# Down products of expert pairs, two pairs in one go every second step

### What does this kernel compute?

```python
def _L0_ffn_ref(x, router_w, router_b, gate_w, up_w, down_w, shared_gate_w, shared_up_w, shared_down_w):
    I, E, K, SCALE = 192, 32, 4, 1.8
    xf = x.reshape(-1, 256)
    top_vals, top_idx = jax.lax.top_k(xf @ router_w.T + router_b, K)
    rw = jax.nn.softmax(top_vals, axis=-1) * SCALE
    combine = jnp.einsum('tke,tk->te', jax.nn.one_hot(top_idx, E), rw)
    g = jax.nn.silu(jnp.einsum('th,eih->tei', xf, gate_w))
    u = jnp.einsum('th,eih->tei', xf, up_w)
    routed = jnp.einsum('tei,ehi,te->th', g * u, down_w, combine)
    sg = jax.nn.silu(xf @ shared_gate_w.T)
    shared = (sg * (xf @ shared_up_w.T)) @ shared_down_w.T
    return routed + shared
...
xn = _layernorm(x, axis=-1)
x = x + _L0_attn_ref(xn, ...) + _L0_ffn_ref(xn, ...)
```

### What does the change do?

The down products of pairs s-2 and s-1 are made together at the end of every even step s from 2 to 14; pairs 14 and 15 stay alone. All four 128-row products come first, then all four 64-row ones. The two pairs take the two halves of each PSUM bank, and only the first pair's product has `start=True`. The hidden activations get a third pair of buffers, VectorE copies four results in a row after all four are closed, and the order of results has four pair results together.

```diff
--- before.py
+++ after.py
@@ -125,12 +125,20 @@
     return seq
 
 
+def downs_at(s):
+
+    if s >= PAIRS - 1:
+        return (s - 1,)
+    return (s - 2, s - 1) if s > 0 and s % 2 == 0 else ()
+
+
 def result_order():
 
     seq = []
     for s in range(1, PAIRS + 1):
-        pair, o = [("P", 2 * s - 2), ("P", 2 * s - 1)], [("O", O_BASE.index(s - 2))] if s - 2 in O_BASE else []
-        seq += o + pair
+        seq += [("O", O_BASE.index(s - 2))] if s - 2 in O_BASE else []
+        for p in downs_at(s):
+            seq += [("P", 2 * p), ("P", 2 * p + 1)]
     return seq
 
 
@@ -273,13 +281,13 @@
         ysb = y_mem[:, :].rearrange("p (a b) -> p a b", a=YRING)
         mask_half = y_mem[:, 0:NT * E].bitcast(BF16).rearrange("p (t k e) -> p t k e", t=NT, k=TOPK // 2)
         prod = y_mem[:, 0:NA * E].rearrange("p (a b) -> p a b", a=NA)
-        h_mem = sb("h_mem", [P, 12 * P + 2 * I + 2 * P])
+        h_mem = sb("h_mem", [P, 15 * P + 3 * P])
         blk_hot = xb_mem[:, 0:NA * NB // 2].bitcast(BF16).rearrange("p (a b) -> p a b", a=NA)
         blk_code = h_mem[:, 0:NA * NB].bitcast(BF16).rearrange("p (a b) -> p a b", a=NA)
         silA = h_mem[:, 0:2 * P].rearrange("p (a b) -> p a b", a=2)
         silC = h_mem[:, 2 * P:4 * P].rearrange("p (a b) -> p a b", a=2)
-        hA = h_mem[:, 4 * P:8 * P].rearrange("p (a b) -> p a b", a=4)
-        hC = h_mem[:, 8 * P:10 * P].rearrange("p (a b) -> p a b", a=2)
+        hA = [h_mem[:, i * P:(i + 1) * P] for i in (4, 5, 6, 7, 15, 16)]
+        hC = [h_mem[:, i * P:(i + 1) * P] for i in (8, 9, 17)]
         silO = h_mem[:, 12 * P:12 * P + I]
         hO = h_mem[:, 12 * P + I:12 * P + 2 * I]
         hTO = h_mem[:, 10 * P:12 * P]
@@ -449,7 +457,8 @@
 
         def down_bank(p, j):
 
-            return ps_dn[j][:, 0:D] if p < PAIRS - 1 else ps_sd[1][j][:, 0:D]
+            half = p % 2 if p < PAIRS - 2 else 0
+            return ps_dn[j][:, half * D:(half + 1) * D] if p < PAIRS - 1 else ps_sd[1][j][:, 0:D]
 
         def x_done(k):
 
@@ -1155,16 +1164,16 @@
 
                 dve.wait_ge(sil_sb, 2 * (n + 1))
                 gu, p, c = ps_gu[n % 2], n // 2, slice(2 * P, 3 * P)
-                need(dve, dn_ps, 2 * (p - 1))
-                nc.vector.tensor_tensor(hA[:, n % 4, :], silA[:, n % 2, :], gu[:, P:2 * P], ALU.mult).then_inc(h_sb, 1)
+                need(dve, dn_ps, 2 * (p - 2))
+                nc.vector.tensor_tensor(hA[n % 6], silA[:, n % 2, :], gu[:, P:2 * P], ALU.mult).then_inc(h_sb, 1)
                 half = slice(0, I2) if n % 2 == 0 else slice(I2, P)
-                nc.vector.tensor_tensor(hC[half, p % 2, :], silC[0:I2, n % 2, :], gu[0:I2, c], ALU.mult).then_inc(h_sb, 1)
+                nc.vector.tensor_tensor(hC[p % 3][half, :], silC[0:I2, n % 2, :], gu[0:I2, c], ALU.mult).then_inc(h_sb, 1)
 
             def take_result(k, ps):
 
                 w = k % YRING
                 need(dve, sent[w], 16 * (k // YRING))
-                nc.vector.tensor_copy(ysb[:, w, :], ps[:, 0:D]).then_inc(ys_sb, 1)
+                nc.vector.tensor_copy(ysb[:, w, :], ps).then_inc(ys_sb, 1)
 
             def multiply_overflow(signal):
                 nc.vector.tensor_tensor(hO[:, 0:P], silO[:, 0:P], ps_og[:, P:2 * P], ALU.mult).then_inc(signal, 1)
@@ -1172,13 +1181,14 @@
 
             def results(s):
 
-                for j in range(2):
-                    dve.wait_ge(dn_ps, 2 * s + j + 1)
-                    take_result(Y_AT["P", 2 * s + j], down_bank(s, j))
+                for p in downs_at(s):
+                    for j in range(2):
+                        dve.wait_ge(dn_ps, 2 * s - 1 + j if s == PAIRS else 2 * s)
+                        take_result(Y_AT["P", 2 * p + j], down_bank(p, j))
 
             def overflow_result(j):
                 dve.wait_ge(od_ps, j + 1)
-                take_result(Y_AT["O", j], ps_og)
+                take_result(Y_AT["O", j], ps_og[:, 0:D])
 
             def expert_step(s):
                 if s < PAIRS:
@@ -1193,7 +1203,7 @@
                 if s == 2:
                     add_residual(NT - 1)
                 if s == PAIRS - 1:
-                    results(s - 1)
+                    results(s)
                 if s < PAIRS:
                     multiply_unit(2 * s + 1)
                 if s == 1:
@@ -1203,8 +1213,8 @@
                 if s - 1 in O_BASE:
                     dve.wait_ge(osil_sb, 2 * (O_BASE.index(s - 1) + 1))
                     multiply_overflow(oh_sb)
-                if 1 <= s and s != PAIRS - 1:
-                    results(s - 1)
+                if s != PAIRS - 1:
+                    results(s)
 
             for t in range(NT):
                 for r in range(HG // 2):
@@ -1570,20 +1580,22 @@
                                                 start=(g == 0), stop=(g == KT - 1))
                 last.then_inc(gu_ps, 1)
 
-            def down(p):
-
-                pe.wait_ge(h_sb, 4 * p + 4)
-                if p >= 1:
-                    pe.wait_ge(ys_sb, Y_AT["P", 2 * p - 1] + 1)
-                w = pair_weights(p)
-                w2 = w.rearrange("p (j c) -> p j c", j=2)[:, :, XW:EW]
-                for j in range(2):
-                    nc.tensor.matmul(ps_dn[j][:, 0:D], hA[:, 2 * (p % 2) + j, :], w[:, j * EW + KT * MB:j * EW + XW],
-                                     start=True, stop=False)
-                for j in range(2):
-                    rows = slice(j * I2, (j + 1) * I2)
-                    nc.tensor.matmul(ps_dn[j][:, 0:D], hC[rows, p % 2, :], w2[rows],
-                                     start=False, stop=True).then_inc(dn_ps, 1)
+            def down(pairs):
+
+                pe.wait_ge(h_sb, 4 * pairs[-1] + 4)
+                if pairs[0] >= 1:
+                    pe.wait_ge(ys_sb, Y_AT["P", 2 * pairs[0] - 1] + 1)
+                for p in pairs:
+                    w = pair_weights(p)
+                    for j in range(2):
+                        nc.tensor.matmul(down_bank(p, j), hA[2 * (p % 3) + j], w[:, j * EW + KT * MB:j * EW + XW],
+                                         start=p == pairs[0], stop=False, skip_group_check=True)
+                for p in pairs:
+                    w2 = pair_weights(p).rearrange("p (j c) -> p j c", j=2)[:, :, XW:EW]
+                    for j in range(2):
+                        rows = slice(j * I2, (j + 1) * I2)
+                        nc.tensor.matmul(down_bank(p, j), hC[p % 3][rows, :], w2[rows],
+                                         start=False, stop=True, skip_group_check=True).then_inc(dn_ps, 1)
 
             def down_one(p, j):
 
@@ -1591,9 +1603,9 @@
                 pe.wait_ge(ys_sb, Y_AT["O", STATIC_O - 1] + 1)
                 w, rows = pair_weights(p), slice(j * I2, (j + 1) * I2)
                 w2 = w.rearrange("p (j c) -> p j c", j=2)[:, :, XW:EW]
-                nc.tensor.matmul(ps_sd[1][j][:, 0:D], hA[:, 2 * (p % 2) + j, :], w[:, j * EW + KT * MB:j * EW + XW],
+                nc.tensor.matmul(ps_sd[1][j][:, 0:D], hA[2 * (p % 3) + j], w[:, j * EW + KT * MB:j * EW + XW],
                                  start=True, stop=False)
-                nc.tensor.matmul(ps_sd[1][j][:, 0:D], hC[rows, p % 2, :], w2[rows],
+                nc.tensor.matmul(ps_sd[1][j][:, 0:D], hC[p % 3][rows, :], w2[rows],
                                  start=False, stop=True).then_inc(dn_ps, 1)
 
             def overflow_gate_up():
@@ -1664,7 +1676,7 @@
                 if s in O_BASE and s - 2 not in O_BASE:
                     overflow_tokens(O_BASE.index(s))
                 if s == PAIRS - 1:
-                    down(s - 1)
+                    down(downs_at(s))
                 if s < PAIRS:
                     gate_up(2 * s + 1)
                 if s == 0:
@@ -1677,8 +1689,8 @@
                     overflow_tokens(O_BASE.index(s))
                 if s - 1 in O_BASE:
                     gate_up_overflow(O_BASE.index(s - 1))
-                if 1 <= s < PAIRS - 1:
-                    down(s - 1)
+                if s < PAIRS - 1 and downs_at(s):
+                    down(downs_at(s))
                 if s == PAIRS:
                     down_one(s - 1, 0)
                     down_one(s - 1, 1)
```

### What did one profiled run look like?

The page is one execution under the profiler, slowest core; times in us unless marked ns, Lnnn a source line. Parts: engine busy times, 40 slices in busy tenths (PEclk is TensorE's granted clock), DMA queues, the critical chain, the costliest instruction groups (busy, mean ns, idle before and its releaser), DMA issues.

```text
span 200.6 us, 4582 instructions
## 1 busy us (share of the span) xinstructions
PE 192.6 (96%) x1590; PEld 142.8 (71%) x1590; DVE 117.0 (58%) x359; ACT 96.7 (48%) x242; POOL 111.9 (56%) x156
## 2 busy tenths in 40 slices
PE   8998999999998899999999999999999999999994
PEld 2666766777566767788888668787867786687763
DVE  3477889898897867674342422433342243426894
ACT  2146238455789343653348547634924931123500
POOL 4124056615979378777777777777777623630000
PEclk9999999999999999999999999999999999999999
DMA  4995999997000039999966534224432425229943
GB/s 128 313 363 197 340 421 433 425 433 327 5 0 0 5 79 388 385 351 378 372 221 178 216 103 142 89 95 132 125 97 87 137 72 206 75 78 333 417 169 131
DMA packets 14999, 42.36 MB, mean 211 GB/s; under 512 B 2677, under 2 KB 6138, under 8 KB 14336
## 3 DMA queue, kind: packets, MB, share of 16 engines
q1 hardware_dynamic: 11376, 33.08, 44.6%
q0 software_dynamic: 3456, 8.92, 13.4%
q10 hardware_dynamic: 144, 0.07, 0.1%
HBM read 34.71 MB, written 7.86 MB: 212 GB/s over the span
## 4 chain that ended last, share of the span: by engine, by line
PE 82%; DVE 9%; ACT 3%; POOL 2%; issue 2%; ACTq 0%; POOLq 0%; DVEq 0%
PE bank L1568 21%; PE bank L1581 7%; PE bank L1774 5%; PE bank L1585 5%; PE bank L1438 5%; PE bank L1448 4%; PE bank L1546 4%; DVE w_mem L1104 3%; PE bank L1360 3%; PE bank L1508 3%; PE bank L1534 3%; PE bank L1605 3%; PE bank L1463 3%; PE bank L1802 2%; ACT xg_mem L590 2%
## 5 line engine op out<-in xcount | busy, mean ns | idle before, releaser
L1568 PE MATMUL bank<-xb_mem,w_mem 128*128 128x128 f32 x384 | 47.9, 276 | 0.2
L837 POOL DMA_INDIRECT y_rows<-y_mem,codes x36 | 36.2, 1007 | 18.1 <-issue 9.3
L1568 PEld LDWEIGHTS bank<-xb_mem,w_mem 128*128 128x128 f32 x384 | 45.2, 192 | 1.5 <-issue 1.2
L829 POOL DMA_INDIRECT xg_mem<-xn_rows,codes x36 | 35.6, 989 | 13.0 <-issue 9.4
L1159 DVE TENSOR_TENSOR h_mem<-h_mem,bank 128x128 f32<-128x128 f32 x32 | 9.2, 287 | 42.0 <-ACT h_mem L640 41.8
L1104 DVE TENSOR_TENSOR w_mem<-bank,w_mem 128x512 f32<-128x512 f32 x32 | 20.1, 683 | 2.8 <-PE bank L1463 2.7
L1167 DVE COPY y_mem<-bank 128x256 f32<-128x256 f32 x36 | 14.0, 421 | 11.0 <-PE bank L1585 9.6
L639 ACT ACTIVATE h_mem<-bank 128x128 f32<-128x128 f32 x32 | 8.9, 277 | 23.8 <-PE bank L1568 23.6
L652 ACT COPY w_mem<-w_mem 128x1024 f32 x16 | 16.0, 1042 | 3.5 <-PE bank L1623 2.4
L1581 PE MATMUL bank<-w_mem,h_mem 128*128 128x256 f32 x60 | 16.1, 392 | 0.0
L629 ACT COPY xb_mem<-bank 128x512 f32<-128x512 f32 x16 | 9.3, 584 | 13.5 <-PE bank L1546 13.3
(11 more groups left out here) (167 smaller groups left out, 326.0 us busy)
## 6 DMA issues: line engine op xcount, KB each, us to landing
w_mem<-w_exp_dram SPq DMA_DIRECT2D x3, 3456.0 KB, 22.2
w_mem<-w_late_dram SPq DMA_DIRECT2D x7, 1152.0 KB, 7.8
w_mem<-y_rows SPq DMA_DIRECT2D x8, 512.0 KB, 7.7
w_mem<-w_qkvg_dram SPq DMA_DIRECT2D x2, 512.0 KB, 6.3
w_mem<-decay_dram SPq DMA_DIRECT2D x2, 512.0 KB, 7.9
xn_rows<-w_mem SPq DMA_DIRECT2D x2, 512.0 KB, 3.4
xnt_rows<-w_mem SPq DMA_DIRECT2D x1, 1024.0 KB, 4.9
w_mem<-w_ovf_dram SPq DMA_DIRECT2D x16, 64.0 KB, 2.6
```

The source lines that it names most:

```text
L829: nc.gpsimd.indirect_dma_start(xg[:, k % RING, :], None, xn_rows, bass.IndirectOffsetOnAxis(ap=codes[:, c, 0:1], axis=0),).then_inc(tok_in ...
L837: nc.gpsimd.indirect_dma_start(y_rows, bass.IndirectOffsetOnAxis(ap=codes[:, c, 1:2], axis=0), ysb[:, k % YRING, :], None, bounds_check=RO ...
L1568: last = nc.tensor.matmul(ps_gu[j][:, m * P:(m + 1) * P], w[:, o:o + P], xbT[:, p % 2, (2 * g + j) * P:(2 * g + j + 1) * P], start=(g == 0 ...
```

### How fast was the old version?

| | us |
|---|---|
| median of 3 runs | 202.85 (202.29 to 202.87) |
| the profiled execution's own time | 202.43 |
| its span | 200.6 |
| PE busy | 192.6 (96%) |
| DVE busy | 117.0 (58%) |
| ACT busy | 96.7 (48%) |
| POOL busy | 111.9 (56%) |
| granted TensorE clock | 0.999 |

### What happened to the run time?

New time over old: 1.0152, so slower.

The changed kernel takes 205.94 us (median of 7 runs, 205.19 to 206.07) against 202.80 us (8 runs of the kernel before beside them). The ratio is 1.0152, with a 95% interval of 1.0136 to 1.0167: 1.5% slower, about 3.1 us. The forecast was 202.4 us, with a range up to 203.5. The profiled execution is the fastest one of the changed kernel, 204.75 us, with a span of 202.9 us (before: 202.43 us, span 200.6), so the traces show 2.3 us of the difference. The granted clock was 1.000.

A forecast was written before the change was run, and what follows sets the result against it. TensorE was taken to set the end, with GpSimd just as full. Merges save 1.4 us, token waits of 0.8 leave 0.6, reading back costs 0.15: about 0.45 us faster, 202.4 us, range 200.9 to 203.5.

The forecast's parts named there:

- GpSimd is full, and later first results delay its last gather until TensorE waits for tokens: GpSimd's alternating gathers and sends, a pair each 2.6 us: last gather forecast to go from 153.56 to about 157.2.
- The merges take 0.2 us each, 1.4 us in all, off TensorE: Seven merges on TensorE, each saving one start and drain of the 64-row products: 7 x 0.2 = 1.4 us.
- The first double step ends near 97.4 us: End of step 2 on TensorE: the first results were forecast to come there, near 97.4 us.
- The first send comes 3.6 us later: GpSimd's first send, after copy and release: near 98.5 instead of 94.82 us, never regained.
- TensorE waits 0.8 us for tokens, near the last gather: Last gather's tokens land near 160.3, transposes call them at 159.5: some 0.8 us wait, leaving 0.6 of 1.4 us.
- Reading back about 1 us later costs 0.15 us: Kernel end: last send near 178.4, not 177.28; results read back about 1 us later, mostly hidden, priced at 0.15 us.
- The strongest other side: Token waits eat the whole gain, late reading back delays VectorE's last sums about 0.8 us: 203.6 us; slower given 0.20.

### Why was the prediction wrong?

The main cause of the measured outcome: up to its last gather GpSimd was as full as TensorE, and the change starves it at the start and does not let it catch up. Before, it issued a gather and a send each 2.6 us without a pause. Now it stands idle for 5.59 us until the first double step has delivered, and for 0.91 us once more in the middle of the row; the last gather goes out at 159.49 instead of 153.56 us. The tokens land nearly as fast as before (in the expert stage 3.3 us after the gather, the median, against 3.0), but they are asked for 5 to 6 us later, and TensorE waits 2.1 us for them. The results are read back 3.1 us later, because the last send goes out at 180.36 instead of 177.28 us. By then GpSimd has caught up (it idles 1.94 us before the first of its last eight sends); what makes it late is the last double step, as said below.

That this row of work makes most of the loss is shown by the two kernels without 24 of their 36 gathers: the kernel before then took 1.0010 of its time and the changed one 1.0033, so about 0.5 us of the 3.1 us is left, with the merged products and the four copies in a row still in it. The kernel with two more gathers ahead points the same way: its trace has no token wait, and its time fell to a ratio of 1.0106, with an interval (1.0050 to 1.0162) that overlaps the changed kernel's. Whether the gathers hurt by their issue on GpSimd alone or partly by their traffic no experiment separated; the profiled executions point to the issue, as the one with two more gathers ahead has all the traffic and a span of 201.1 us, and the one with 24 left out 201.0 us.

Point by point:

- *GpSimd is full, and later first results delay its last gather until TensorE waits for tokens.* Right in kind. This mechanism was forecast, and the trace shows it.
- *The merges take 0.2 us each, 1.4 us in all, off TensorE.* Somewhat too small. TensorE's busy time fell by 1.8 us. A single down step took 1.59 us before (96.00 to 97.59), a merged double one takes 2.88 instead of twice that, 3.18. Made in the same double steps without merging, the kernel took 1.0255 of the time before instead of 1.0152, so the merging is real and pays about one point. The page "TensorEngine Tiling (Array Packing)" of the Trainium skill, section Key Properties, says that changing the tiling mode drains TensorE; the trace agrees: each run of 64-row products costs a fixed part, and eight instructions in one run take 1.06 us where two runs of four took 2 x 0.63.
- *The first double step ends near 97.4 us.* This step failed first: the forecast moved the down products out of step 1 and had no term for the gap that they leave. In step 1 the down products had filled the time in which TensorE waits for VectorE's residual sum. With them gone it is idle for 1.18 us, so step 2 ended at 98.79 us and not near 97.4. With only the first double step undone the kernel took 204.16 us, a ratio of 1.0061, and its trace no longer has the gap, while its token waits stay at 2.3 us.
- *The first send comes 3.6 us later.* It came 5.4 us later (100.27 instead of 94.82). Of the 1.8 us that the forecast lacked, 1.4 are the later end of step 2, and 0.4 the way from there to the send, 1.5 us instead of 1.1.
- *TensorE waits 0.8 us for tokens, near the last gather.* The mechanism was right and the size wrong: 2.1 us, starting at step 8. I followed only the last gather. At step 8 the gather was issued at 122.43 us, and TensorE, ahead by the down products that moved to the even steps, was ready for its tokens near 124.05; before, that gather was issued at 117.12 and its transposes began at 125.32. Near the last gather, where the forecast looked, the wait is only 0.32 us. Every odd step without down products makes TensorE come 1.6 us earlier; the thinnest lead had to be looked for at each of these steps, not at the end.
- *Reading back about 1 us later costs 0.15 us.* Mis-sized. The last send left 3.1 us later, because eight sends of 1.29 us now follow the last double step, and that step itself ended 1.2 us later than its counterpart. VectorE waited 1.67 us for the rows, the last shared products waited for VectorE, and about 0.75 us reached the end. With two more gathers ahead the last gather was back at 153.56 and the last send still went out at 178.73, 1.5 us later than before; so about half of the delay of the last send belongs to the row of eight sends itself.
- *The strongest other side: the token waits eat the whole gain and the late reading back costs 0.8 us, 203.6 us.* Both terms came out about so (2.1 us of waits for 1.8 us gained, and 0.75 us), but the gap in step 1 was missing here too, and the measured 205.94 us lies 2.3 us above it.

The sum of the traces: -1.8 us of TensorE work, +1.2 us gap in step 1, +2.1 us token waits, +0.25 us before the down products of pair 14 (which wait for four copies now, not two), +0.75 us at the end makes +2.5 us, against a difference of the spans of 2.3 us. Against the forecast of 0.45 us faster, the token waits were 1.3 us more, the gap 1.2 us that stood nowhere, the reading back 0.6 us more, the wait before pair 14 another 0.25 us, and the merges 0.4 us better. The profiled execution was the fastest of the changed kernel; the medians differ by 3.1 us, and where the remaining 0.8 us lies in the slower executions no trace shows.

The rival cause that the ring of four result buffers holds up VectorE and so the expert chain hardly counts. With six buffers these waits (12.4 us on VectorE) were gone and the kernel still took 1.0131. With two more gathers ahead TensorE waits 0.93 us in step 8 behind such a wait, but with most gathers left out it waits 0.83 us at the same place where VectorE waited for no buffer: ScalarE makes two copies of overflow weights (2.0 us together) before the activation that is needed. That wait is a further price of the change, since step 7 has no down products any more to cover it; in the changed kernel the token wait of 1.25 us lies over it.

### What carries over to other kernels?

When work on the busiest engine is put off to be made in one go, ask what the engine did in the holes that this leaves, and who lives on its results: an engine that issues transfers back to back has no slack, and the first delay stays until its row of work has a pause. Two engines can be full although the busy shares show one (here 96% and 56%): the share is a mean over the whole span, and the 0.30 us with which each indirect DMA is issued are not counted. In the kernel before, between 94.5 and 153.5 us, where GpSimd never pauses, it is busy for 44.9 of 59 us; read its timeline for pauses. Then compare issue and use at every step for the thinnest lead, and count how many sends follow the last result.

### What did the runs show of the hardware?

In a row without a pause an indirect DMA of 128 rows of 1 KB held GpSimd for 1.28 to 1.33 us, about 1.0 us of it busy and 0.30 us of issue; its data had landed 2.5 us (sends) and 3.1 us (gathers) after its start, the medians of the kernel before. The page "Perfetto Trace Analysis" of the Trainium skill, section DMA Instruction — SWDGE (GPSIMD), says that the recorded end of such an instruction is the end of descriptor generation and not of the data's movement; the trace agrees, since what waits for the data is released 1.3 us or more after the recorded end.

The 128-row products of a pair that directly follow a run of 64-row products took 1.06 us to the next line instead of 0.96 (97.88 to 98.94 against 96.29 to 97.25 in the unmerged double step), so leaving the 64-row products costs TensorE too, and the merging saved 0.41 us against that form and 0.3 us against two steps apart.
